# One language-model block on one core: the first 512 tokens' embedding, norm and first four gates issued in two halves

### Which function is being tuned?

```python
h = where(is_text, tok_emb[id], codebook[id - 8000] @ proj_w.T)      # 2048 tokens x 512
n = layernorm(h)
gates = n @ W_in.T                                                   # 1024 columns
gate_x, gate_a = sigmoid(gates[:512]), sigmoid(gates[512:])
log_a = -8 * gate_a * tile(softplus(a_param)); a = exp(log_a)
b = sqrt(1 - exp(2 * log_a)) * gate_x * n
h = h + scan(h_t = a_t * h_(t-1) + b_t)                              # along 1024 tokens, 2 sequences
n = layernorm(h)
h = h + top-2-of-8 experts(n) (64 wide, silu(gate) * up, down, LoRA of rank 16)
```

### What does the change do?

For block 0, tokens 0 to 255 are taken through embedding, norm, transposes and the first four gates ahead of tokens 256 to 511, on every engine's order. The first four gates become two passes of 256 columns. The four transposes that kept TensorE occupied between the halves go; the fourteen ahead of the first half stay. Gates five to eight keep 512 columns and stand around block 1's latents, projection and transposes in other places than before. GpSimd computes the first half's deviation ahead of block 1's text gathers, and the second half's ahead of block 1's latent gathers. The second piece of the gate weights is loaded when the first half's text rows are there.

```diff
--- before.py
+++ after.py
@@ -257,11 +257,13 @@
             for n in range(4):
                 sp.dma_start(win_stage[n].rearrange("p c t -> p (c t)"),
                              w_in[:, piece(n)]).then_inc(win_in[n], 16)
+                if n == 1:
+                    sp.wait_ge(text_in_0[1], ROWS_IN // 2)
                 if n == 0:
                     sp.dma_start(router_raw[:, :, :], router).then_inc(small_in, 16)
                     sp.dma_start(select_raw, selector).then_inc(small_in, 16)
                     sp.dma_start(rank_sb[:, :, :], rank).then_inc(small_in, 16)
-                    sp.wait_ge(text_in_0[1], ROWS_IN // 2)
+                    sp.wait_ge(text_in_0[0], ROWS_IN // 2)
             sp.wait_ge(text_in, ROWS_IN)
             for n in range(FW // PIECE):
                 if n == 1:
@@ -370,6 +372,19 @@
                                            win_lo[:, m, k, :], x_hi[:, k, at], x_lo[:, k, at],
                                            k == 0, k == KC - 1)
                 mm.then_inc(gate_done, 1)
+
+            def first_half_gates(h, ms):
+
+                pe.wait_ge(x1_lo_ready, (h + 1) * TT // 2)
+                at = slice(h * BT // 2, (h + 1) * BT // 2)
+                for m in ms:
+                    pe.wait_ge(win_hi_ready, m + 1)
+                    pe.wait_ge(win_lo_dve, m + 1)
+                    for k in range(KC):
+                        mm = split_product(ring[m][:, at], win_hi[:, m, k, :], win_lo[:, m, k, :],
+                                           x2_hi[:, k, at], x2_lo[:, k, at], k == 0, k == KC - 1)
+                    if h == 1:
+                        mm.then_inc(gate_done, 1)
 
             def gates(b, embed_next):
 
@@ -533,25 +548,21 @@
             keep_warm(14)
             turn_1(0, 0)
             turn_1(0, 1)
-            keep_warm(4)
+            first_half_gates(0, range(KC))
             turn_1(0, 2)
             turn_1(0, 3)
-
-            gate(0, 0)
-            gate(0, 1)
+            first_half_gates(1, range(KC))
             turn_latents(1)
-            gate(0, 2)
+            gate(0, 4)
             project(1, 0)
-            gate(0, 3)
+            gate(0, 5)
             project(1, 2)
-            gate(0, 4)
-            gate(0, 5)
+            gate(0, 6)
             turn_1(1, 0)
             turn_1(1, 1)
-            gate(0, 6)
+            gate(0, 7)
             turn_1(1, 2)
             turn_1(1, 3)
-            gate(0, 7)
 
             pe.wait_ge(ffn_hi_ready, FW // PIECE)
             pe.wait_ge(ffn_lo_dve, FFN_DVE)
@@ -709,14 +720,14 @@
                 .then_inc(router_hi_ready, 1)
             act.activation(select[:, :, :].rearrange("p c r -> p (c r)"), select_raw, ACT.Copy)\
                 .then_inc(select_ready, 1)
+            high_1(0, 0)
+            high_1(0, 1)
             high_win(2)
             high_win(3)
-            high_1(0, 0)
-            high_1(0, 1)
+            high_1(0, 2)
+            high_1(0, 3)
             high_win(4)
-            high_1(0, 2)
             high_win(5)
-            high_1(0, 3)
             high_win(6)
             high_win(7)
             high_ffn(0)
@@ -737,14 +748,14 @@
             decays(0, 0)
             gate_tanh(0, 4)
             gate_tanh(0, 5)
+            decays(0, 1)
+            gate_tanh(0, 6)
             high_1(1, 0)
             high_1(1, 1)
-            decays(0, 1)
-            gate_tanh(0, 6)
+            decays(0, 2)
+            gate_tanh(0, 7)
             high_1(1, 2)
             high_1(1, 3)
-            decays(0, 2)
-            gate_tanh(0, 7)
             decays(0, 3)
             roots(0)
             with act.Fori(0, NB - 2) as i:
@@ -1028,21 +1039,21 @@
             split_first(0, 0, 2, (latents_in_0[0], ROWS_IN // 2), 0)
             low_win(0)
             low_win(1)
+            embed(0, 0)
             split_first(0, 2, 4, (latents_in_0[1], ROWS_IN // 2), 2)
-            embed(0, 0)
-            embed(0, 2)
             dve.wait_ge(select_ready, 1)
             norm_1(0, 0)
             norm_1(0, 1)
+            low_1(0, 0)
+            low_1(0, 1)
+            embed(0, 2)
+            low_win(2)
+            low_win(3)
             norm_1(0, 2)
-            low_1(0, 0)
             norm_1(0, 3)
-            low_1(0, 1)
             low_1(0, 2)
             low_1(0, 3)
             split_first(1, 0, TT, (latents_in, ROWS_IN), 4)
-            for m in range(2, WIN_DVE):
-                low_win(m)
             dve.wait_ge(router_hi_ready, 1)
             dve.tensor_tensor(router_hi_lo[:, :, E:2 * E], router_raw[:, :, :],
                               router_hi_lo[:, :, 0:E].bitcast(F32), ALU.subtract)\
@@ -1253,9 +1264,8 @@
                 pool.wait_ge(idx_step, 5)
                 gather_text(0, text_in_0[h], half)
             pool.wait_ge(pool_set, 5)
+            inverse_std(0, moments1, rstd1, stats1_done, rstd1_ready, 0, 0, 2)
             gather_text(1)
-            pool.wait_ge(pool_set, 3)
-            inverse_std(0, moments1, rstd1, stats1_done, rstd1_ready, 0, 0, 2)
             inverse_std(0, moments1, rstd1, stats1_done, rstd1_ready, 2, 2, 4)
             gather_latents(1)
             for m in range(WIN_DVE, 2 * KC):
```

### What does the profiler show before the change?

How to read it: one execution, slowest core, us unless ns; L and a number is a source line. 1 busy time by engine, 2 the same in 40 slices (tenths; PEclk the granted TensorE clock), 3 DMA queues, 4 the chain that set the end, 5 groups by cost and what they waited for, 6 DMA issues and landing times.

```text
span 344.6 us, 4309 instructions
## 1 busy us (share of the span) xinstructions
PE 309.6 (90%) x1446; PEld 244.2 (71%) x1446; DVE 229.9 (67%) x422; ACT 129.7 (38%) x201; POOL 124.9 (36%) x107
## 2 busy tenths in 40 slices
PE   0577976979799999999799999998899999999996
PEld 0356754858578778888578778886777777877784
DVE  5576889896978996306978995368445997364231
ACT  5133953851471731222572631214365421112210
POOL 6788869857600354002600352008000451001220
PEclk9999898999999999999999999999999999999999
DMA  3275520022000001100000001100000001100002
GB/s 111 82 265 176 201 62 1 7 77 79 0 3 0 0 2 61 61 0 0 0 0 0 0 0 61 63 1 0 0 3 0 0 2 61 61 3 0 0 30 91
DMA packets 6591, 13.47 MB, mean 39 GB/s; under 512 B 1738, under 2 KB 2073, under 8 KB 6576
## 3 DMA queue, kind: packets, MB, share of 16 engines
q1 hardware_dynamic: 4352, 10.05, 8.1%
q0 software_dynamic: 1792, 2.91, 3.1%
q10 hardware_dynamic: 432, 0.33, 0.3%
HBM read 10.90 MB, written 4.19 MB: 44 GB/s over the span
## 4 chain that ended last, share of the span: by engine, by line
PE 65%; DVE 16%; issue 7%; POOL 5%; DMA 1%; ACT 0%; DVEq 0%; POOLq 0%
PE ring L281 14%; PE ring L283 13%; PE ring L282 13%; PE rows L281 5%; PE rows L283 5%; PE rows L282 5%; DVE chan L837 3%; DVE normed L796 3%; PE turn L312 2%; PE ring L404 2%; POOL hidden L1173 2%; POOL rstd L1203 2%; DVE chan L854 1%; PE turn L343 1%; DVE ffn_lo L959 1%
## 5 line engine op out<-in xcount | busy, mean ns | idle before, releaser
L1226 POOL TENSOR_TENSOR xg_lo<-prod,xg_hi 128x512 fp32r<-128x512 f32 x20 | 33.8, 1696 | 85.8 <-ACT xg_hi L652 85.8
L281 PE MATMUL ring<-x_hi,ffn_hi 128*128 128x512 f32 x144 | 58.5, 406 | 0.0
L283 PE MATMUL ring<-x_hi,ffn_lo 128*128 128x512 f32 x144 | 56.3, 391 | 0.0
L282 PE MATMUL ring<-x_lo,ffn_hi 128*128 128x512 f32 x144 | 56.2, 391 | 0.0
L281 PE MATMUL ring<-xg_hi,win_hi 128*128 128x512 f32 (+1 forms) x108 | 41.0, 380 | 0.0
L1200 POOL TENSOR_SCALAR rstd<-moments 128x4 f32<-128x4 f32 (+1 forms) x9 | 2.4, 264 | 104.7 <-DVE moments L773 104.6
L283 PE MATMUL ring<-xg_hi,win_lo 128*128 128x512 f32 (+1 forms) x108 | 39.6, 367 | 0.0
L282 PE MATMUL ring<-xg_lo,win_hi 128*128 128x512 f32 (+1 forms) x108 | 39.6, 366 | 0.0
L281 PEld LDWEIGHTS ring<-x_hi,ffn_hi 128*128 128x128 f32 x144 | 27.0, 188 | 8.2 <-issue 2.9
L796 DVE TENSOR_SCALAR normed<-hidden,moments,rstd 128x512 f32<-128x512 f32 (+1 forms) x32 | 26.2, 839 | 9.0 <-POOL rstd L1203 8.7
L281 PE MATMUL rows<-ffn_hi,xg_hi 128*128 128x512 f32 x80 | 32.2, 403 | 0.0
(11 more groups left out here) (147 smaller groups left out, 624.5 us busy)
## 6 DMA issues: line engine op xcount, KB each, us to landing
out<-hidden SPq DMA_DIRECT2D x16, 256.0 KB, 2.0
hidden<-w_ffn SPq DMA_DIRECT2D x4, 512.0 KB, 5.8
decay<-w_in SPq DMA_DIRECT2D x2, 512.0 KB, 4.7
mix<-w_in SPq DMA_DIRECT2D x2, 512.0 KB, 6.8
prod<-w_ffn SPq DMA_DIRECT2D x2, 512.0 KB, 3.6
chan<-w_ffn SPq DMA_DIRECT2D x1, 512.0 KB, 3.7
chan<-proj ACTq DMA_DIRECT2D x1, 256.0 KB, 4.8
latents<-codebook,image_idx POOLq DMA_INDIRECT x16, 2.6
```

The lines of the kernel that those rows point to most:

```text
L281: pe.matmul(acc, w_hi, x_hi, start=first, stop=False)
L282: pe.matmul(acc, w_hi, x_lo, start=False, stop=False)
L283: return pe.matmul(acc, w_lo, x_hi, start=False, stop=last)
L1226: pool.tensor_tensor(xg_lo[:, c, :], prod[:, c % 3, :], xg_hi[:, c, :].bitcast(F32), ALU.subtract)\
```

### How fast was the old version?

| what | us |
| --- | --- |
| time, median of 3 (range) | 345.37 (345.02 to 345.54) |
| the profiled execution: span | 344.6 |
| TensorE matmul busy in the span | 309.6 (90%) |
| VectorE, GpSimd, ScalarE busy | 229.9, 124.9, 129.7 |
| block 0, third gate (12 matmuls of 512 columns), start to next product's start | 34.55 to 38.97 |
| block 0, fourth gate, the same | 39.89 to 42.62 |
| VectorE, 49.03 to 64.7: idle stretches that the timeline lists | none |

### Did it help?

The kernel now needs 3.2% more time.

The changed kernel took 356.83 us, median of four (355.69 to 357.64), against 345.40 us (345.02 to 345.54). The ratio is 1.0321, with a 95% interval of 1.0293 to 1.0349: slower by 11.4 us. The profiled execution after has a span of 353.9 us, 9.3 us more than the one of before; it is the shortest of its four (spans 353.9 to 355.8 us), and the 344.6 us of before lie above the 343.4 us that an execution of the median time (345.37 us) spanned, so 9.3 us is a low reading of the loss.

What follows compares the result with a forecast made beforehand. The prediction took block 1's relay and VectorE's work behind it as the bound, not TensorE's work. Latents 5.2 us late, 1.7 back from a gate, 0.4 back before the scan: about 3 us later, 348.3 us, range 345.6 to 350.3.

Steps and rivals of the forecast that it cites:

- The path: Block 1's latents, projection, embedding and norm, then VectorE's work until the scan, set the end; earlier gates remove nothing from it.
- The late second half: VectorE reaches block 0's second-half embedding near 24 us instead of 17.63; block 1's latents land near 35.7, 5.2 us later.
- One gate stands before the projection as before, at 2.7 us instead of 4.4: On TensorE ahead of block 1's projection: the gate there is shorter, so 1.7 us come back.
- the sum: Block 1's embedding and norm about 3.5 us later, 0.4 us given back: about 3 us later at the scan.
- The cast of block 1's latents: On VectorE, beside GpSimd's splitting of weights: said to take 2.85 us again.
- forecast delay of 3.5 us at block 1's embedding: Block 1's embedding and norm start about 3.5 us later: latents 5.2 us late, 1.7 us back from the gate.
- The last stretch: From block 1's norm to block 0's scan: the last gate, done early, gives back some 0.4 us.
- no listed gap: VectorE works without a listed wait from block 1's norm at 49.03 us, while TensorE's transposes wait until 77.45.
- The first half's transposes: On TensorE in block 0: start near 21.4 us instead of 22.40, behind fourteen filling transposes (3.19 us) moved 0.6 us later.
- The faster filling: Filling transposes at twice the pace, 1.5 us back; part of the way to 344.5 us; faster by over 0.2%: chance 0.11.

### Why the prediction had the direction right and the size wrong

The main cause: the change leaves block 1's latents on TensorE behind both passes of block 0's first four gates, and puts the fifth gate between the latents and their projection. The fifth gate writes the bank (one of four PSUM buffers) of the first, so it has to wait until ScalarE has read that bank with its tanh. The wait took 2.69 us and the gate 4.28, all of it ahead of the projection. With both projections alone moved ahead of the fifth gate, the kernel took 350.16 us instead of 356.83: 6.7 of the 11.4 us lost.

- **The path.** It was said that a relay sets the end (block 1's latents, projection, embedding and norm, then VectorE's work up to block 0's scan), and that gates done earlier bring nothing to it. Right: block 1's embedding came 8.59 us later, block 0's scan ended 9.3 us later, and the span grew by 9.3 us.

- **The late second half.** It was said that VectorE, waiting in order for the first half, reaches the second half's embedding near 24 us and that block 1's latents therefore land near 35.7. They did: 23.99 and 35.54. But it isn't what costs the time. With the gathers alone put back ahead of the second half's deviation, the latents waited for nobody and the kernel still took 356.06 us. TensorE came to them only behind the second pass of gates, and in the changed kernel that was just 0.7 us before they were ready; the two paths ended nearly together, and the prediction followed just one of them.

- **The step that failed: "One gate stands before the projection as before, at 2.7 us instead of 4.4".** Before, that gate was the third, which writes a bank that nobody has used. Now it is the fifth, which can't start before the first tanh. ScalarE's order has the copy of the latents ahead of that tanh, and the function table is loaded there too: the copy (0.60 us), the load (1.28) and the tanh (0.60) make up nearly all of the 2.69 us that TensorE waited from the end of the transposes. And the gate took 4.28 us, not 2.7: after that stretch without a matmul its rows change from 0.23 to 0.43 us from start to start, that is from the 2.4 to the 1.2 GHz level, and the granted clock from 43.1 to 47.4 us was 0.64 of full speed. Together that is 2.69 + 1.58 = 4.3 us that the sum lacked. The third gate of the kernel before had run as slowly (granted clock 0.62 from 34.5 to 39.0), so nothing came back where the sum had taken 1.7 us off.

- **The cast of block 1's latents.** Put at 2.85 us, it took 3.75: 0.9 us more. With the three terms the forecast delay of 3.5 us at block 1's embedding becomes 3.5 + 4.3 + 0.9 = 8.7 us; 8.59 was measured.

- **The last stretch.** The early eighth gate was to give back 0.4 us before the scan. The stretch from block 1's norm to the end of the scan grew by 0.7 us instead: ScalarE's new order has decays (its exponentials for block 0) ahead of block 1's high parts, and VectorE waited 2.27 us for them, most of which another place gave back (the last clamp, VectorE's last step but one ahead of the scan, took 0.43 us instead of 2.19). Two otherwise equal kernels, one with the new order and one with the old, took 29.21 and 28.44 us for this stretch in their traces (28.42 before). It was also said that VectorE has no listed gap from block 1's norm on. That holds up to 64.7 us; behind it the kernel before has waits of 0.78 and 0.37 us.

- **The first half's transposes.** They were said to start near 21.4 us, behind filling transposes that begin 0.6 us later than before and take 3.19 us again. They started at 21.52, but by luck: the early load of weights held up the second half's latents, so that the filling began 1.9 us later (19.60 for 17.69), and in this execution it took 2.08 us instead of 3.19. The faster filling, named as part of a way to a faster kernel, came and gained nothing beyond the forecast. With the loads alone put back the kernel took 356.66 us.

What stays open is about 1% of the time. With the halves kept and block 1's whole relay moved ahead of the second pass, the kernel took 349.29 us, 3.9 us more than before, though block 1's first embedding started at 38.09 us, before the 39.69 of the kernel before. In that kernel the first tanh starts at 42.03 us, against 36.46 in the kernel before, since it needs the first gate over all 512 tokens and the weights' low parts; the feed-forward weights' high parts stand behind it, and VectorE's second embedding of block 1 behind those, 1.2 us late. GpSimd's gathers ahead of the deviation then made the norm 1.4 us later still. With the low parts of the weights made earlier as well, the gathers no longer stood in the way, but the first tanh started at 42.27, now held by the first gate, and the kernel took 350.32 us. The first gate ended 3.9 us later than with the relay alone moved; about half of that was TensorE's clock, which behind waits of 1.95 and 0.78 us stood at the 1.2 GHz level (0.50 to 0.51 of full speed) through the projection and that gate's second pass. That the late first tanh is the main part of the rest is read from the traces and wasn't tried by itself. The time of the many small matmuls doesn't explain it: the two passes over four gates took 12.1 us on TensorE in that kernel, the four gates before 12.9 (the third of them at 0.62 of full speed).

### What carries over to other kernels?

Work cut into halves and drawn forward on one engine changes what stands between two steps of another block's chain: list for every step of that chain what it follows on each engine, and for each matmul that is moved into it, who has to read its bank first. When two late paths meet at one place, removing the one that the chain names gains only up to the other; find both before sizing either. A gap that opens on TensorE ahead of a product can cost twice, as a wait and as a slower product behind it: here 2.69 and 1.6 us.

### What did the runs show of the hardware?

The same cast of block 1's latents (128x256 f32) took 0.29 us where GpSimd was idle. Beside GpSimd's subtractions of the weights' low parts it took 1.29 and 1.35 us in three kernels and 2.85 to 3.93 us in four. Two rows of the timeline of VectorE, the first with the relay ahead of the second pass, the second with the loads alone put back:

```profile
30.72 0.29 DVE L1034 CAST latent_parts<-latents 128x256 fp32r<-128x256 f32 x1
```

```profile
35.54 3.93 DVE L1031 CAST latent_parts<-latents 128x256 fp32r<-128x256 f32 x1 [2.34 <-DMA latents<-codebook,image_idx]
```

The Trainium skill ("SBUF — State Buffer", section "Who interferes with whom") says that VectorE in a two-port mode and GpSimd share one pair of ports, and that whichever comes second is blocked, not slowed. The traces agree that the two get in each other's way: the cast grew to as much as thirteen times its length, and only beside GpSimd's subtractions. How long a block lasts differs: about one of GpSimd's subtractions (about 1.3 us each) in three kernels. In the other four the cast ended 0.15 to 0.17 us behind the last of four subtractions and had outlasted more than one of them, so there the measured block is longer than one instruction, and what sets its length stays open.

The switch of ScalarE to tanh cost 1.29 us, from the start of the table load at 41.11 to the start of the tanh at 42.40. The Trainium skill ("ScalarE: Activation LUTs", section "What ACT_TABLE_LOAD costs") gives 1.28 us for the load and 1.38 us of drain with it; the trace agrees with the first, and no stretch as long as the second shows here, neither between the load and the tanh nor ahead of the load, which began 0.02 us behind ScalarE's copy, so for this switch the measured 1.29 us stands.
